# Attention's rows and state in tables of run rows plus node rows: one kernel of four graph layers, before and after

### Which function is being tuned?

```python
x = layernorm(x + mean_layer(x, edge_weight1, src, dst))      # x1
x = layernorm(x + two_gated_convs(x, src, dst))               # x2
x = layernorm(x + edge_attention(x, src, dst, edge_attr_16))  # x3
x = layernorm(x + two_weighted_convs(x, src, dst, edge_weight))

# two_weighted_convs, one of its two steps:
w   = segment_softmax(ew, dst)          # with a loop of weight 1 at every node
agg = segment_sum(w * h[src], dst) / count
out = agg @ W
# edge_attention: the softmax and the sum go over the edges of one *source* row,
# and read the rows of the destinations.
```

### What was edited?

The run rows and the node rows of x2, of the attention's state and of x3 now stand in one table each, like `h1_tab` and `h2_tab`: `x2_tab`, `attn_tab` and `x3_tab` have ALL = 50,176 + 100,000 rows. x1's rows carry two places instead of one, the head's and the tail's, and `first_gate` keeps both (`src_head`, `src_tail`).

```diff
-    x2_run = dram("x2_run", [BLOCKS * P, G * D])
-    x3_run = dram("x3_run", [BLOCKS * P, G * D])
-    x1_tab = dram("x1_tab", [N, 65])
+    ALL = RUN + N
+    WIDE = -(-ALL // (2 * CHUNK)) * 2
+    x1_tab = dram("x1_tab", [N, D + 2])
-    attn_x = dram("attn_x", [N, D])
-    attn_tab = dram("attn_tab", [N, 72])
-    x3_tab = dram("x3_tab", [N, D])
+    x2_tab = dram("x2_tab", [ALL, D])
+    attn_tab = dram("attn_tab", [ALL, 72])
+    x3_tab = dram("x3_tab", [ALL, D])
...
# segments (fl): the place of the tail, worked out like that of the head
+            row_of_line(row)
+            ln.then(v.tensor_tensor(line_i[:], line_i[:], deg[:], ALU.add))
+            ln.then(v.tensor_scalar(line_i[:], line_i[:], -1.0, None, ALU.add))
+            row_of_line(tail_row)
...
# mean_runs (ma)
-                nc.scalar.activation(out[s][:, :, D], st["head_row"][:, cols], ACT.Copy).then_inc(labelled, 1)
+                nc.scalar.activation(out[s][:, :, D:D + 2], st["end_rows"][:, cols, :], ACT.Copy).then_inc(labelled, 1)
-                sp.dma_start(table_rows(st["attn_x"], first_node(st, n)), flat(z_out[s][:])).then_inc(z_stored[s], 16)
+                sp.dma_start(table_rows(st["x2_tab"], first_node(st, n) + st["RUN"]), flat(z_out[s][:])
+                             ).then_inc(z_stored[s], 16)
...
# spread_mean (mb)
+                nc.vector.tensor_scalar(spare[s][:], st["src_key"][:, cols], st["N"] - 0.5, OUTSIDE, ALU.is_gt, ALU.mult)
...
# first_gate (ga)
-                nc.scalar.activation(st["src_pos"][:, bass.ds(back(n) * G, G)], ends[s][:, :, P], ACT.Copy
-                                     ).then_inc(located, 1)
+                nc.scalar.activation(st["src_head"][:, cols], ends[s][:, :, P], ACT.Copy)
+                nc.scalar.activation(st["src_tail"][:, cols], ends[s][:, :, P + 1], ACT.Copy).then_inc(located, 1)
...
# second_gate (gb): `place` (ACT) and every wait on `scattered` go as well
-                sp.dma_start(st["x2_run"][bass.ds(n * P, P)], flat(out[s][:])).then_inc(stored[s], 16)
+                sp.dma_start(run_rows(st["x2_tab"], n), flat(out[s][:])).then_inc(stored[s], 16)
-            def scatter(n, i, s):
-                pool.wait_ge(placed, n + 1)
-                pool.wait_ge(finished, n + 1)
-                hold(pool, ph.passed)
-                for q in range(G):
-                    nc.gpsimd.indirect_dma_start(
-                        st["attn_x"], bass.IndirectOffsetOnAxis(ap=put_i[s][:, q:q + 1], axis=0), out[s][:, q, :],
-                        None, bounds_check=st["N"] - 1, oob_is_err=False).then_inc(scattered[s], 16)
+            nc.vector.tensor_tensor(st["src_put"][:], st["src_put"][:], st["src_tail"][:], ALU.add)
...
# attention_sums (att): the same transfers, by place instead of by node
-                gather_rows(nc, [(ends[s][:, q, D:P], q) for q in tiles], st["attn_x"], src_i[s], gathered[s], ph.passed)
+                gather_rows(nc, [(ends[s][:, q, D:P], q) for q in tiles], st["x2_tab"], src_i[s], gathered[s], ph.passed)
...
# dense_attention (da): CHUNKS is now WIDE = 148
-    CHUNKS, bank, rows, ident = st["CHUNKS"], st["bank"], st["rows"], st["ident"]
+    CHUNKS, ALL, bank, rows, ident = (st[k] for k in ("WIDE", "ALL", "bank", "rows", "ident"))
-                sp.dma_start(flat(x[s][:]), table_rows(st["attn_x"], row)).then_inc(loaded[s], 16)
+                sp.dma_start(flat(x[s][:]), table_rows(st["x2_tab"], row)).then_inc(loaded[s], 16)
...
# sage_first (sa): forward instead of backward, too
-            def keep_x(n, i, s):
-                sp.wait_ge(gathered[s], 128 * (i + 1))
-                hold(sp, ph.passed)
-                run = st["x3_run"][bass.ds(back(n) * P, P)].rearrange("p (t w) -> p t w", t=G)
-                sp.dma_start(run, ends[s][:, :, 0, :]).then_inc(x_kept[s], 16)
+            def load_own(n, i, s):
+                if not fresh(n):
+                    sp.wait_ge(weighing, n - 1)
+                    hold(sp, ph.passed)
+                sp.dma_start(ends[s][:, :, 0, :], run_rows(st["x3_tab"], n).rearrange("p (t w) -> p t w", t=G)
+                             ).then_inc(own_in[s], 16)
-                gather_rows(nc, [(ends[s][:, q, 0, :], q) for q in range(G)], st["x3_tab"], dst_i[s], gathered[s],
-                            ph.passed)
...
# sage_second (sb): forward; the scatter takes the tails
-                sp.dma_start(flat(res[s][:]), st["x3_run"][bass.ds(back(n) * P, P)]).then_inc(res_in[s], 16)
+                sp.dma_start(flat(res[s][:]), run_rows(st["x3_tab"], n)).then_inc(res_in[s], 16)
```

More of the change, by code:

```diff
@@ L881, in _ @@
             v.tensor_tensor(ce[:], wx[:], deg[:], ALU.mult)
-            ln.then(v.tensor_tensor(full[:], deg[:], head[:], ALU.mult))
+            ln.then(v.tensor_tensor(full[:], deg[:], tail[:], ALU.mult))
             v.tensor_tensor(cs[:], sx[:], full[:], ALU.mult)
@@ L888, in _ @@
             v.tensor_scalar(st["dst_g"][:], st["dst_key"][:], float(N - 1), None, ALU.min)
-            for k, (mark, put) in enumerate(((st["is_tail"], st["tail_put"]), (st["is_head"], st["head_put"]))):
-                ln.then(v.tensor_scalar(moved[k][:], mark[:], -OUTSIDE, OUTSIDE, ALU.mult, ALU.add))
-                v.tensor_tensor(put[:], st["dst_key"][:], moved[k][:], ALU.add)
+            ln.then(v.tensor_scalar(moved[:], st["is_tail"][:], -OUTSIDE, OUTSIDE, ALU.mult, ALU.add))
+            v.tensor_tensor(st["tail_put"][:], st["dst_key"][:], moved[:], ALU.add)
         @block.scalar
@@ L954, in _ @@
                 sheet(k)
+            pe.wait_ge(rows_ready, 2)
+            sheet(9)
 def fill(eng, tab, src, filled, pace=None):
@@ L1915, in rows_of @@
                     pool.wait_ge(located, n - 1)
-                gather_rows(nc, [(ends[s][:, q, D:129], q) for q in range(G)], st["x1_tab"], src_i[s], gathered[s],
+                gather_rows(nc, [(ends[s][:, q, D:P + 2], q) for q in range(G)], st["x1_tab"], src_i[s], gathered[s],
                             ph.passed)
@@ L2181, in _ @@
             over_pairs(pool, BLOCKS, step)
-            scatter(BLOCKS - 1, BLOCKS // 2 - 1, 1)
-            for s in (0, 1):
-                pool.wait_ge(scattered[s], 64 * (BLOCKS // 2))
         @block.vector
@@ L2318, in step @@
                     open_gate(*ahead(n, i, s, 1))
-                place(n, i, s)
                 squares(n, i, s)
@@ L2488, in load_near @@
                     hold(sp, ph.passed)
-                sp.dma_start(flat(near[s][:]), st["x2_run"][bass.ds(back(n) * P, P)]).then_inc(near_in[s], 16)
+                sp.dma_start(flat(near[s][:]), run_rows(st["x2_tab"], back(n))).then_inc(near_in[s], 16)
             def load_same(n, i, s):
@@ L3129, in step @@
                     load_same(*ahead(n, i, s, 2))
-                if there(n + 1, BLOCKS):
-                    keep_x(*ahead(n, i, s, 1))
+                    load_own(*ahead(n, i, s, 2))
                 store_h(n, i, s)
@@ L3138, in _ @@
                 load_same(s, 0, s)
-            keep_x(0, 0, 0)
+                load_own(s, 0, s)
             over_pairs(sp, BLOCKS, step)
             for s in (0, 1):
-                for sem in (x_kept, stored, h_stored):
+                for sem in (stored, h_stored):
                     sp.wait_ge(sem[s], 16 * (BLOCKS // 2))
@@ L3249, in put_share @@
                     hold(act, ph.passed)
-                nc.scalar.activation(pay[s][:, :, D], st["share"][:, bass.ds(back(n) * G, G)], ACT.Copy
+                nc.scalar.activation(pay[s][:, :, D], st["share"][:, bass.ds(n * G, G)], ACT.Copy
                                      ).then_inc(shared, 1)
```

146 lines of the change are left out of this document (73 added, 73 removed).

### Where does the old version spend its time?

One profiled execution on the slowest core, in us unless ns is written; L12 is line 12 of the kernel. 1 busy time (PEld: TensorE's weight loads), 2 busy tenths in 40 slices (PEclk: granted clock), 3 DMA queues, 4 the chain that ended last, 5 costly groups with the idle time before them and its releaser, 6 DMA issues. The chain is left out here.

```text
span 9466.9 us, 124812 instructions
## 1 busy us (share of the span) xinstructions
PE 4808.3 (51%) x20749; PEld 3640.8 (38%) x20749; DVE 6464.2 (68%) x16197; ACT 4116.3 (43%) x10802; POOL 6074.4 (64%) x6003
## 2 busy tenths in 40 slices
PE   5220007776543665444467667676666566642222
PEld 1000005555333443222256666665333454542222
DVE  5776768888787666666678888887999554543333
ACT  0667856666422222444434444444888433321111
POOL 0776757777577666777756666664111677777777
PEclk7555557888655666555566666666888666665555
DMA  3000014444322444333311111112333344432222
GB/s 141 8 8 24 7 28 140 143 147 144 90 46 52 100 103 93 82 84 86 83 37 38 38 38 38 38 38 60 131 133 132 114 139 136 138 110 62 61 60 49
DMA packets 825077, 757.14 MB, mean 80 GB/s; under 512 B 451636, under 2 KB 567674, under 8 KB 821594
## 3 DMA queue, kind: packets, MB, share of 16 engines
q1 hardware_dynamic: 636860, 589.28, 20.3%
q0 software_dynamic: 188160, 167.28, 9.3%
HBM read 458.32 MB, written 309.38 MB: 81 GB/s over the span
## 5 line engine op out<-in xcount | busy, mean ns | idle before, releaser
L2590 DVE CUSTOM_DVE_ANT_0 att_junk<-bank,att_away 128x512 f32<-128x512 f32 x1568 | 978.0, 683 | 121.0 <-PE bank L2770 108.5
L1007 PE MATMUL bank<-att_payload,att_match 128*128 128x68 f32 x3136 | 576.9, 362 | 197.5 <-issue 99.1
L1007 PEld LDWEIGHTS bank<-att_payload,att_match 128*128 128x128 f32 x3136 | 565.5, 278 | 241.9 <-issue 241.9
L2529 POOL DMA_INDIRECT attn_tab<-att_new,att_put_i x392 | 390.6, 997 | 405.8 <-DVE att_new L2627 313.6
L483 POOL DMA_INDIRECT half_sorted<-ka_out_row,ka_put_i x392 | 397.1, 1013 | 283.3 <-ACT ka_put_i L616 168.8
L2864 POOL TENSOR_TENSOR da_res<-da_res,rows 128x512 f32<-128x512 f32 x98 | 124.5, 1271 | 691.8 <-DMA da_res<-attn_x 691.8
L1056 POOL DMA_INDIRECT ga_ends<-x_tab,ga_src_i x392 | 419.0, 1069 | 214.4 <-ACT ga_src_i L1998 113.3
L686 POOL DMA_INDIRECT edges<-kb_out_row,kb_put_i x392 | 423.3, 1080 | 154.2 <-issue 122.8
L1626 POOL DMA_INDIRECT x_tab<-mb_run,mb_put_i x392 | 416.4, 1062 | 144.1 <-issue 104.6
L1056 POOL DMA_INDIRECT sa_ends<-x_tab,sa_dst_i x392 | 390.2, 995 | 157.2 <-issue 132.9
L1056 POOL DMA_INDIRECT ma_ends<-in_x,ma_dst_i x392 | 414.0, 1056 | 119.5 <-issue 114.0
(11 more groups left out here) (508 smaller groups left out, 17778.7 us busy)
## 6 DMA issues: line engine op xcount, KB each, us to landing
da_agg<-attn_tab SPq DMA_DIRECT2D x98, 288.0 KB
attn_tab<-ka_attn_start SPq DMA_DIRECT2D x24, 1152.0 KB
x_tab<-ma_wide SPq DMA_DIRECT2D x98, 260.0 KB
ma_xn<-in_x SPq DMA_DIRECT2D x98, 256.0 KB
h_tab<-ma_h_out SPq DMA_DIRECT2D x98, 256.0 KB
attn_x<-ma_z_out SPq DMA_DIRECT2D x98, 256.0 KB, 2.6
ga_same<-same_next SPq DMA_DIRECT2D x196, 128.0 KB, 2.9
gb_same<-same_prev SPq DMA_DIRECT2D x98, 256.0 KB
```

Source lines behind the costliest of these rows:

```text
L1007: ins = self.nc.tensor.matmul(bank[:, u * w:(u + 1) * w], self.match[s][:, t, u * P:(u + 1) * P], self.payload[s][:, t, :], start=(t == 0) ...
L2529: nc.gpsimd.indirect_dma_start(st["attn_tab"], bass.IndirectOffsetOnAxis(ap=put_i[s][:, q:q + 1], axis=0), new[s][:, q, :], None, bounds_c ...
L2590: ins = nc.vector.tensor_tensor_reduce(junk[h % 2][:, q, :], logit_t[h % 2][:], away[s][:, q, :], 1.0, -2.0 * BIG, ALU.subtract, ALU.max, ...
```

### What were the times without the change?

| what | value |
|---|---|
| time, median of 3 runs | 9453.82 us (9452.29 to 9460.39) |
| the profiled execution | 9469.0 us |
| its span | 9466.9 us |
| PE / PEld busy | 4808.3 us (51%) / 3640.8 us (38%) |
| DVE busy | 6464.2 us (68%) |
| ACT busy | 4116.3 us (43%) |
| POOL busy | 6074.4 us (64%) |
| granted clock of TensorE, mean | 0.627 of full |
| moved by DMA | 757.14 MB, mean 80 GB/s |

### What did the forecast say?

POOL's issue of indirect DMAs was taken to bound gb and sa, VectorE to bound da. Terms: gb -320, sa -315, da +407, small things +10, together -218 us, giving 9236 us; range 9140 to 9400.

### What happened to the run time?

Faster: a run takes 1.7% less time than it did.

The changed kernel took 9300.65 us (median of 4 runs, 9290.54 to 9306.38) against 9456.0 before (median of 4): a ratio of 0.983, 95% interval 0.982 to 0.985, or 155 us less. The forecast was 218 us less, 9236 us. Its profiled execution has a span of 9304.6 us, 162 less than before.

A forecast was written before the change was run, and what follows sets the result against it.

The forecast's parts named there:

- What bounds gb and sa before: POOL's issue of indirect DMAs sets gb at 10.35 us a block and sa at 10.52.
- (b): gb: loop of index copy, four gathers, landing and way back over two buffers, 13.65 us for two blocks, 6.8 a block.
- VectorE's 7.1: gb: VectorE in order takes 6.95 to 7.15 us a block; 7.1 taken as the new pace, gaining 320 us.
- PE's wait for gathers mostly gone: gb: sign expected in the profile after, with the stage near 720 us and POOL waiting for ACT's index copy.
- What is late next is the chain of the dense part: sa: the chain through PE, ACT and VectorE sets 7.3 us a block, between 6.4 and 8.2, gaining 315 us.
- Rival A: sa: PE stays at the lower clock, 8.6 us a block, gain 189 instead of 315; whole 9362 us; chance 0.20.
- B's upper level: sa: rival with PE nearly throughout at the upper clock, 6.4 us a block, gain 403; whole 9148 us; chance 0.13.
- Rival C: gb and sa: gathers lengthen beside denser VectorE, 8.7 and 8.8 us a block; whole 9536 us, slower; chance 0.09.
- da: Stage da: 50 more chunks at VectorE's 8.13 us each, +407 us, covered by nothing.
- fl: Stage fl: nine VectorE steps more, one sheet more on PE and ACT, two steps fewer at the end, +5 us.
- ga: Stage ga: one more small copy on ACT ahead of the index copy, +5 us, bounds 0 and 20.
- ka's fill: Stage ka: filling attn_tab moves 14.5 MB more, 34 us, hidden while DMA engines stand idle, so no cost.

The follow-up runs named there:

- the early row numbers: Changed kernel with ScalarE's copy of the row numbers issued earlier, one block further ahead, in gb and sa: 9172.05 us, 0.969 of the kernel before.
- filler: Changed kernel with four more 128-column transposes of a constant on PE in each block of sa: sa 783.9 us, against 777.0.
- with the filler as well: Kernel with the early row numbers, plus the same four PE transposes in each block of sa: sa 618.3 us, against 683.
- shortening the chain alone: Changed kernel with only ScalarE's copy of the turned node rows moved ahead of the squares in sa: sa 755.9 us, against 777.

### Why was the prediction right, point by point?

- **The sum and its sign**: the sign right, the sum a third too large, 218 us against 162 of span. It was off by 45 us in sa and 16 in gb; the other terms together gave 5 back.
- **What bounds gb and sa before** (POOL's issue): right. Giving the DMAs back gave the time back, 1037 and 1051 us.
- **gb, "(b) The gather loop ... 6.8 us a block" beside VectorE's 7.1**: the right two loops, the wrong order. (b) was mis-sized by some 1.0 us over two blocks: 0.57 for POOL's start behind the index copy (the 0.3 was read between DMAs that follow one another, in a stage in which POOL hardly waited), 0.35 for the gathers with one beside a scan, 0.15 for the landing, -0.05 for the rest. At 7.35 it stands over VectorE, which sets 6.90 us once the row numbers come early. The sign "PE's wait for gathers mostly gone" did not come either: 548.6 us before, 234.0 after, and 12.5 with the early row numbers.
- **sa, "What is late next is the chain of the dense part"**: this step failed. I worked out the loop of the gathers for gb and not for sa, though the same two buffers and the same copy stand there. Moving that copy gave 94 us; shortening the chain alone gave 21. The chain itself was sized well: the blocks that did not wait took 7.5 us, near the 7.3 I forecast. But 7.3 was a middle chosen between two clock levels, so that it lies between the 7.80 with the gathers in the way and the 6.83 without is luck.
- **Rival A (the lower clock stays)**: not so, the clock rose to 0.77; and it was not what held sa (filler: 0.84, no gain). B's upper level was reached by no block of the changed kernel; with the early row numbers 39 of 92 had it, and with the filler as well all (591.3 us over 96 steps of the scan, 6.16 against B's 6.4).
- **Rival C (gathers lengthen beside a denser VectorE)**: its price did not come. The mean gather in gb went from 980 to 1061 ns, mostly because the first of four began beside a scan (1309 ns in the mean); it was 970 with VectorE at 88%, when the first of four no longer did. Its mechanism is real in single instructions: the gather at 4101.05 ends 0.75 us after the scan does, and takes 1.37 us.
- The Trainium skill ("SBUF — State Buffer", Who interferes with whom) says of the shared ports that whoever issues first holds them for the whole instruction. The da_recip rows agree (0.175 us free, up to 1.254 beside an addition of 1.26).
- **da**: right, 410 against 407 us; nothing covered it. **fl**: 4.6 against 5. **ga**: 1.5 against 5, inside its bounds. **ka's fill**: its transfers ended near 159 us before and near 194 after, 35 later, and ka took 692.6 and 692.7 us: hidden as said.

### What carries over to other kernels?

When half of an engine's queue is taken away, work out every loop that passes through what is left, with its wake-up and landing times, in each stage that changes; the engine that was full becomes one link of a loop in which all wait in turn. A small instruction that feeds such a loop (a 0.2 us copy of row numbers) belongs where its inputs are ready, not at the top of a step behind long work. And ask for the order of the limits: the same filler cost 7 us while the gathers set the pace, and gave 65 once they did not.

### What did the runs show of the hardware?

- A GpSimd that stood idle for its row numbers started its first gather 0.87 to 0.88 us after the copy had ended, at 4101.05, 7901.53 and 7911.31 alike; over 96 blocks each of gb and of sa it was 0.83 to 0.88. Between gathers that follow one another it is 0.30. Two of them in the timeline of sa:

```profile
7900.46 0.19 ACT L3243 ACTIVATE sa_src_i<-src_tail 128x4 int32 x1
...
7901.53 0.94 POOL L1068 DMA_INDIRECT sa_ends<-x_tab,sa_src_i  x1 [0.82 <-ACT sa_src_i L3243]
...
7910.24 0.19 ACT L3243 ACTIVATE sa_src_i<-src_tail 128x4 int32 x1
...
7911.31 1.16 POOL L1068 DMA_INDIRECT sa_ends<-x_tab,sa_src_i  x1 [5.08 <-ACT sa_src_i L3243]
```

- What lengthened gathers was which instruction VectorE ran beside them, more than how full VectorE was. In gb of the changed kernel 96 gathers began beside the scan that reads `gb_same` and `gb_pay`, both in the on-chip memory SBUF; they took 1317 ns in the mean. The 95 that began beside the other scan, which reads one input from TensorE's result memory (`bank`), took 943. One of the latter kind, to be held against the gather at 4101.05 above:

```profile
4102.34 1.27 DVE L2202 TENSOR_TENSOR_SCAN gb_ends_t<-gb_same,gb_ends_t,bank 64x512 f32<-64x512 f32 x1
...
4102.73 0.94 POOL L1068 DMA_INDIRECT gb_ends<-h_tab,gb_src_i  x1 [0.31 <-issue]
```

- Dummy transposes in PE's pauses took the granted clock of sa from 0.85 to 0.99 where the gathers no longer held the stage, and the 512-column pair from 2 x 854 to 2 x 650 ns.
- Scatters in sb took 1001 ns in the mean instead of 1021, 8 us over the stage, against its difference of 7. What does it was not tried.
